# Reordering the routing groups, one V product and the routed down products in a two-block transformer kernel

**Trace summary.** How to read it: one execution, slowest core, us unless ns; L and a number is a source line. 1 busy time by engine, 2 the same in 40 slices (tenths; PEclk the granted TensorE clock), 3 DMA queues, 4 the chain that set the end, 5 groups by cost and what they waited for, 6 DMA issues and landing times.

```text
span 157.7 us, 4274 instructions
## 1 busy us (share of the span) xinstructions
PE 141.8 (90%) x1554; PEld 99.8 (63%) x1554; DVE 111.9 (71%) x319; ACT 92.7 (59%) x211; POOL 80.6 (51%) x99
## 2 busy tenths in 40 slices
PE   7669899999989896999999899879999889989992
PEld 2155367777764444899999855346677567534792
DVE  0499987889687888295655338689999995629371
ACT  3177988986824461345565143687778596577520
POOL 7186976664668547316676704358886621300000
PEclk9999999999999999789999999999999999999999
DMA  5999999996612002655430031000000000000012
GB/s 125 296 413 411 312 261 242 250 238 127 154 34 56 29 24 67 124 113 96 89 60 16 5 92 47 0 0 4 0 4 2 4 0 0 4 0 0 0 49 84
DMA packets 21077, 15.11 MB, mean 96 GB/s; under 512 B 4773, under 2 KB 19623, under 8 KB 20802
## 3 DMA queue, kind: packets, MB, share of 16 engines
q1 hardware_dynamic: 19746, 13.26, 34.2%
q0 software_dynamic: 736, 1.07, 2.2%
q10 hardware_dynamic: 576, 0.53, 1.0%
HBM read 7.87 MB, written 6.91 MB: 94 GB/s over the span
## 4 chain that ended last, share of the span: by engine, by line
PE 51%; DVE 16%; ACT 12%; issue 10%; DMA 6%; POOL 2%; POOLq 0%; SPq 0%; ACTq 0%; DVEq 0%
PE pair L1098 22%; PE bank L1098 22%; PE bank L1191 4%; DMA xr<-x_in 3%; ACT big L599 3%; DVE Sa L816 2%; ACT Pe L594 2%; DVE Sa L793 2%; ACT xn L496 2%; DMA sorted_rows<-xs,slot 1%; DVE big L1002 1%; DMA big<-sorted_rows 1%; POOL rstd L339 1%; PE pair L1465 1%; DVE st L749 1%
## 5 line engine op out<-in xcount | busy, mean ns | idle before, releaser
L365 POOL TENSOR_TENSOR Sx<-Sa,mx 128x512 f32<-128x512 f32 x21 | 22.0, 1047 | 13.4 <-DVE mx L818 6.6
L339 POOL TENSOR_TENSOR rstd<-ve,nhalf 128x2 f32<-128x2 f32 x16 | 11.7, 730 | 24.6 <-DVE ve L757 24.4
L594 ACT ACTIVATE Pe<-Sx 128x512 f32<-128x512 f32 x32 | 19.7, 632 | 2.7 <-POOL Sx L365 1.9
L455 POOL DMA_INDIRECT routed_rows<-big x15 | 14.6, 973 | 11.7 <-ACT big L708 6.2
L599 ACT ACTIVATE big<-bank 128x512 f32<-128x512 f32 x32 | 18.0, 595 | 4.3 <-PE bank L1191 4.2
L1191 PE MATMUL bank<-cst,Pe 128*128 128x128 f32 x128 | 18.4, 279 | 1.1 <-ACT Pe L594 0.9
L1191 PEld LDWEIGHTS bank<-cst,Pe 128*128 128x128 f32 x128 | 14.0, 140 | 6.8 <-ACT Pe L594 3.6
L1098 PE MATMUL bank<-Vx,big 128*64 128x18 f32 x448 | 15.6, 212 | 2.0 <-ACT big L599 2.0
L1098 PEld LDWEIGHTS bank<-Vx,big 128*64 128x64 f32 x448 | 14.2, 138 | 4.9 <-ACT big L599 4.7
L1045 DVE SCALAR_TENSOR_TENSOR Sx<-Sa,pair 128x256 f32<-128x256 f32 x15 | 6.3, 421 | 10.1 <-ACT Sa L704 10.0
L496 ACT ACTIVATE xn<-xr,nmr,rstd 128x128 f32<-128x128 f32 x22 | 9.9, 487 | 5.4 <-DVE nmr L763 5.3
(11 more groups left out here) (177 smaller groups left out, 316.4 us busy)
## 6 DMA issues: line engine op xcount, KB each, us to landing
sorted_rows<-empty SPq DMA_DIRECT2D x1, 4752.0 KB, 30.0
wgu<-rgu SPq DMA_DIRECT2D x1, 2048.0 KB, 11.0
wdn<-rdn SPq DMA_DIRECT2D x1, 1024.0 KB, 13.5
big<-sorted_rows SPq DMA_DIRECT2D x15, 66.0 KB, 2.1
ctxT<-ctx_in SPq DMA_DIRECT2D x2, 256.0 KB, 4.5
xr<-x_in SPq DMA_DIRECT2D x2, 256.0 KB, 5.2
wf<-ffn SPq DMA_DIRECT2D x1, 512.0 KB, 4.5
Kx<-KT SPq DMA_DIRECT2D x16, 32.0 KB
```

Source lines behind the costliest of these rows:

```text
L339: pool.tensor_tensor(rstd[:, w], ve[:, w], nhalf[:, w], ALU.pow).then_inc(s_pow, 1)
L365: pool.tensor_tensor(Sx[:, hh, :].rearrange("p (h k) -> p h k", h=HH), Sa[:, (2, n % 2)[hh], :].rearrange("p (h k) -> p h k", h=HH), last_ ...
L455: pool.indirect_dma_start(out=y_dram, out_offset=bass.IndirectOffsetOnAxis(ap=XS.bitcast(U32)[:, j, D:D + 1], axis=0), in_=ys[:, j, :], in ...
L594: act.activation(Pe[:, u % 3, :], Sx[:, hh, :], ACT.Exp).then_inc(s_exp, 1)
```

**Timings so far.**

| | before |
|---|---|
| median of 3 runs | 160.45 us |
| lowest, highest | 159.57, 161.05 us |
| profiled execution, its own time | 159.56 us |
| its span | 157.7 us |
| mean granted TensorE clock | 0.988 |
| busy: PE / DVE / ACT / POOL | 141.8 / 111.9 / 92.7 / 80.6 us |
| chain that ended last | PE 51%, DVE 16%, ACT 12%, issue 10%, DMA 6%, POOL 2% |

**Computes.**

```python
def L0_ffn(x, gate_w, shared_gate, shared_up, shared_down, r_gate, r_up, r_down):
    shared_out = swiglu(x, shared_gate, shared_up, shared_down)      # 128 -> 256 -> 128
    logits = x @ gate_w.T                                            # 8 experts
    top_id, score = argmax(logits), sigmoid(max(logits))
    xs = x * score[:, None]
    routed = sum over e of swiglu(where(top_id == e, xs, 0), r_gate[e], r_up[e], r_down[e])
    return shared_out + routed

x = x + tanh(g_xattn[0]) * L0_xattn(layernorm(x), ctx)
x = x + tanh(g_ffn[0])   * L0_ffn(layernorm(x))
x = x + tanh(g_xattn[1]) * L1_xattn(layernorm(x), ctx, bias, mask)   # k = ctx @ w_k.T, v = ctx @ w_v.T
x = x + tanh(g_ffn[1])   * L1_ffn(layernorm(x))
```

**Modification.** It moves work within the programs of the engines:

- VectorE: the last group's `pick` and `place` stand ahead of the shared part's step 1; step 0 is done in one piece behind the third group's; `place(1)` moves into the statistics of the last piece.
- TensorE: in the same stretch, the shared part's products, the layer-1 K products, transpositions, logits and ranks take another order, with five more products on zeros.
- ScalarE normalises piece 3 ahead of the shared part's second tanh; GpSimd computes its `rstd` ahead of the third scatter.
- `v_proj(1, 0)` and its two copies stand ahead of the routed loop, whose first transposition waits for the copies (they read the same bank).
- In the loop, down of tile j-2 instead of j-3 is done in iteration j.
- The sync engine reads the table of overflow rows after it has issued the first eight loads.
- Behind the loop, `v_proj(1, 1)` follows the low-rank product at once, ScalarE copies the first half of its result ahead of the gather load that it issues, and the products on zeros lie otherwise.

```diff
+        CLOSE = 0
+        def down_tiles(j):
+            return [w for w in range(SLOT_TILES) if j == w + (3 if w < CLOSE else 2)]
@@ sync @@
-            sp.wait_ge(s_row, 1)
-            first = table(row0, (ROW_TILES - 1) * P, mybir.EngineType.SP)
             sp.wait_ge(d_scat, 16 * TILES)
             for j in range(E):
                 sp.dma_start(XS[:, j, :], xs_dram[j * T:j * T + P, :]).then_inc(d_xs[j], 16)
+            sp.wait_ge(s_row, 1)
+            first = table(row0, (ROW_TILES - 1) * P, mybir.EngineType.SP)
@@ gpsimd @@
             scale_rows(1)
+            rstd_of(1, 3)
...
             scatter(2)
-            rstd_of(1, 3)
             scatter(3)
@@ scalar @@
                     shared_tanh(0)
                     score_tanh(2)
-                    shared_tanh(1)
                     normalise(q, 3)
                     xnT_evac(q, 3)
+                    shared_tanh(1)
                     score_tanh(3)
...
+            for e in range(2):
+                v_evac(1, 0, e)
             for j in range(SLOT_TILES + 3):
...
-                if j >= 3:
-                    w = j - 3
+                for w in down_tiles(j):
                     act.wait_ge(s_y, w + 1)
                     act.activation(ys[:, w, :], bank[6 + w % 2][:, 0:D], ACT.Copy).then_inc(s_ys, 1)
-            for c in range(CH):
-                for e in range(2):
-                    v_evac(1, c, e)
-                if c == 0:
-                    act.wait_ge(d_yscat, 16 * SLOT_TILES)
-                    act.dma_start(yg[:, 1, :], y_dram[P:2 * P, :]).then_inc(d_yg[0], 16)
+            v_evac(1, 1, 0)
+            act.wait_ge(d_yscat, 16 * SLOT_TILES)
+            act.dma_start(yg[:, 1, :], y_dram[P:2 * P, :]).then_inc(d_yg[0], 16)
+            v_evac(1, 1, 1)
@@ vector @@
-                    place(1)
-                    out_stats(0, 3)
-                    step(0, (0,))
+                    out_stats(0, 3, lambda: place(1))
                     pick(2)
-                    sum_groups(3)
                     mean_rstd(q, 3)
                     place(2)
+                    sum_groups(3)
                     scale_rows(2)
-                    step(0, (1,))
-                    step(1)
+                    step(0)
                     pick(3)
                     place(3)
+                    step(1)
                     tile_table()
@@ tensor, attention(0) @@
-                if layer == 1:
-                    keep_warm(1, 2)
+                if layer == 0:
+                    pe.wait_ge(s_slot, 1)
+                keep_warm(1, 2)
                 o_transpose(layer, 6)
                 o_transpose(layer, 7)
                 if layer == 0:
                     logits(1)
+                    keep_warm(1, 1)
                     out_proj(0, 6)
                     out_proj(0, 7)
                     step(0, (0,))
                     ranks(1)
+                    keep_warm(1, 2)
+                    xn_transpose(q, 2)
                     step(0, (1,))
-                    xn_transpose(q, 2)
+                    logits(2)
                     step(1, (0,))
-                    logits(2)
+                    ranks(2)
                     step(1, (1,))
-                    ranks(2)
+                    xn_transpose(q, 3)
                     k_proj(1, (0,))
-                    xn_transpose(q, 3)
+                    logits(3)
                     k_proj(1, (1,))
-                    logits(3)
-                    step(2, (0,))
                     ranks(3)
-                    step(2, (1,))
+                    step(2)
                     step(3)
                     shared_down(0)
@@ tensor, routed loop @@
+            v_proj(1, 0)
             keep_warm(2, 3)
...
             for j in range(SLOT_TILES + 3):
                 if j < SLOT_TILES:
                     pe.wait_ge(d_xs[j], 16)
+                    if j == 0:
+                        pe.wait_ge(s_ve, CH + 1)
...
-                if j >= 3:
-                    routed_down(j - 3)
+                for w in down_tiles(j):
+                    routed_down(w)
             shared_down(1)
-            v_proj(1, 0)
             pe.wait_ge(s_shr, CH)
             pe.wait_ge(d_lora, 16)
             mm(bank[4][:, :], lor[:, 0:D], lor[:, D:D + F1]).then_inc(s_wl, 1)
-            keep_warm(5, 4)
             v_proj(1, 1)
             keep_warm(5, 4)
-            pe.wait_ge(s_ys, SLOT_TILES)
-            keep_warm(6, 3)
             pe.wait_ge(s_ve, 2 * CH)
+            keep_warm(5, 4)
             for n in range(POURED):
                 for hh in range(2):
                     pour_bias(n, hh)
+            pe.wait_ge(s_ys, SLOT_TILES)
+            pe.wait_ge(s_ve_, stat_count(2, 0))
             keep_warm(6, 3)
             pe.wait_ge(s_pow, stat_count(2, 0))
-            keep_warm(6, 3)
+            keep_warm(6, 2)
             xn_transpose(2, 0)
```

More of the change, by code:

```diff
@@ L844, in add_out, with out_stats @@
                                          op0=ALU.mult, op1=ALU.add).then_inc(s_res, 1)
-            def out_stats(layer, a):
+            def out_stats(layer, a, between=None):
                 dve.wait_ge(s_res, (0, RES_L1)[layer] + a + 1)
-                stats(2 * layer + 1, a)
+                stats(2 * layer + 1, a, between)
             def pick(g):
```

**After the run.** The kernel now needs 2.1% more time.

| | before | after |
|---|---|---|
| median, all runs of the comparison | 161.15 us (10 runs) | 163.48 us (10 runs) |
| profiled execution, its own time | 159.56 us | 163.67 us |
| its span | 157.7 us | 161.7 us |

The ratio of the changed kernel to the kernel before is 1.0213, 95% interval 1.0158 to 1.0268: slower, by some 3.4 us (0.0213 x 161.15). The profiled execution of before is one of its quick ones (159.56 us against a median of 161.15), so the 4.0 us between the two spans are somewhat more than the medians show; what follows reads where they arise. The change adds lines, so the same instruction has another line number (L1098 is now L1100).

A forecast was written before the change was run, and what follows sets the result against it. It took a chain from last scatter to loop end as the bound, TensorE pacing the steady loop at 1.45 us a tile. 0.9 + 1.4 + 0.25 = +2.55 us gave 163.0, shaded to 162.6 us, range 159.6 to 164.4.

The forecast's parts named there:

- The terms: Whole kernel: loop start +0.9 us, loop +1.4 us, behind the loop +0.25 us, together +2.55 us.
- The loop starts later: Ahead of the loop: V's product and copies delay first copy and gate product to 64.75 from 63.84 us, +0.9 us.
- The sooner routing: Routing: the last group's pick ahead of step 1 brings its rows about 0.35 us sooner, without reaching the loop.
- The other outcome it weighed: Start 0.35 us sooner, pace of 1.45 us held, recovered clock gains 1.6 us: 158.5 us; over 1% faster given 0.13.
- The pace: Routed loop: down one step sooner makes two tiles take 3.18 us, 1.59 us a tile instead of 1.45.
- The clock: Loop start: V's product fills TensorE's idle time, so gate loads of tiles 1 and 2 avoid reduced clock (1.58, not 0.97 us).
- Behind the loop: After the loop: ScalarE's gather load waits for a V copy, spare products on zeros absorb nearly all: +0.25 us.

**Why the prediction was right in direction and too small.**

The main cause: ScalarE issues one of the two gather loads for the first residual, and the change puts V's copy ahead of it. That copy waits for a chain through TensorE and VectorE (shared down product, its residual, low-rank product, V's second product), so the load went out at 94.71 us although the scattered rows had landed by 92.93, when the sync engine issued the other one. With the load put back ahead of the copy, and nothing else, the kernel took 160.63 us instead of 163.48, the median of the kernel before (ratio 1.0023, 0.9983 to 1.0063). With that move alone put into the kernel before, it took 163.61 us beside 160.59 (ratio 1.0152, 1.0042 to 1.0262).

It is not the only cost. In executions with a mean granted clock of 0.998 to 1.0 the changed kernel took 162.86 to 163.29 us, the same with the load put back 160.44 to 160.84, and the kernel before 158.79 to 159.25 (its lowest time beside the changed kernel was 158.72). So at full clock, by the medians of these groups (163.24, 160.62 and 159.06 us), 2.6 of 4.2 us go with the load, and 1.6 us stay. The median of the kernel before hides these 1.6 us, because most of its executions ran at a reduced clock in part. The later end of the loop is the likely source of what stays, but with the down products put back as well the best times were no better (160.42 to 160.87 us), so how it divides stays open.

- **Forecast.** 162.6 us, slower. Measured: 163.48, slower, ratio 1.0213. Direction and range held; the forecast of 2.15 us over the then known 160.45 compares with about 3.4 us. The terms had given 2.55 us, of which 0.4 was then taken off; the terms were nearer.
- **The loop starts later (+0.9 us, because V's product and its copies stand ahead of it).** Right, +0.71 us. The terms named for it add up to 64.58 us and not to the 64.75 it gave (61.5 + 1.1 + 1.28 + 0.7), which is +0.74. The sooner routing (0.6 us at the first load of a tile) did not reach the loop, as said. The other outcome it weighed, 158.5 us, wanted V's copies done before the tiles land; they ended at 63.74 us, and the first transposition waited 0.78 us for them.
- **The pace (1.59 us a tile instead of 1.45, by the 2.62 us from gate/up to down).** Right: 1.58 us, and the 2.62 us did not change. From the first gate/up loads to the last it was +0.95 us instead of +1.4: +1.49 from tile 3 to tile 14, less 0.54 on the first three tiles, whose loads no longer run at the reduced clock. With the down products alone one step later again the kernel took 162.00 us, 1.48 less than the changed one; with this part alone in the kernel before, the last down product came 1.88 us later.
- **The clock.** Forecast: the slow gate/up loads of tiles 1 and 2 (1.58 and 1.83 us before) would run at full clock, since V's product fills TensorE's idle time ahead of the loop. The trace shows 0.97 us for both, with 0.78 us of idle time instead of 1.56, and it was in the sum. One execution of the old order showed 0.97 us too, after 1.46 us of idle time, so this gain isn't there every time.
- **Behind the loop (+0.25 us). This is the step that failed.** It said that ScalarE's load would wait for a V copy, but that spare products on zeros absorb nearly all of that. The wait was seen; its size was not. From the last down loads to the first residual it took 8.78 us instead of 6.93, +1.85 us. The products on zeros only hide this for the first pair's transposition, which came 0.6 us later against the last down product. They can't hide it for the other pairs: VectorE does the four residuals one behind the other, 1.4 to 1.9 us apart, and ScalarE's copy for the second Q came 3.13 us later than before. Then TensorE idled for 1.57 us and its clock fell in the profiled execution, to a mean of 0.79 and 0.78 in two stretches of 4 us where before it was 1.00. All of this together: the span is 4.0 us longer, of which 1.66 had arisen by the end of the loop and 2.3 behind it, where 0.25 were forecast. The clock is the smaller part: of the ten executions three kept a mean clock of 0.998 to 1.0 and took 162.86 to 163.29 us, six had 0.989 or 0.990 and took 163.19 to 164.56 us, and one had 0.969 and took 166.93 us.
- **Why the loop's delay counted in full.** Once the load hangs on V's copy, it hangs on the last down product. The last scatter does not to the same degree. GpSimd ran behind with its scatters: before the change the last one started 1.60 us after ScalarE had finished the copy that it sends (90.00 and 88.40), with the change 0.76 us (90.83 and 90.07). So it starts 0.83 us later (90.83 against 90.00) although the last down product is 1.66 us later. With the load first, the first residual is only 0.79 us later than before (95.09 against 94.30).
- **The landing.** ScalarE's load took 3.08 us instead of 2.2, and 3.4 us where the kernel before was made to issue it late, some 0.9 us of the residual's delay of 3.5 us. In both, three loads of 128 KB by the sync engine had been issued ahead of this one of 64 KB, while the sync engine's own of 64 KB, issued ahead of them, landed in 1.8 and 1.9 us. The Trainium skill, page "DMA: Bandwidth & Descriptors", section "Issuing engines are not separate DMA queues", says that loads issued by different engines share the same 16 DMA engines. These times fit that as far as they go. That this sharing is the cause was not tested by itself, and one issued at the same moment as its pair, ahead of the three, once took 4.0 us too, which stays open.

**What to carry to other kernels.**

A wait placed ahead of a DMA issue in an engine's program delays the transfer, however short the issue itself is: when an instruction is moved ahead of an issue, ask what that instruction waits for, and not how long it takes. Here the copy took 0.60 us and the load went out 1.78 us after the sync engine's. Follow a delay to every consumer, in each engine's order: here the filler work hid most of it for the first consumer only, and the four pieces done one behind the other passed it on nearly whole (3.51 us at the first residual, 3.13 at the copy for the second Q). In a software pipeline, moving a consumer one step closer is free only if the latency between them, plus what stands behind it in the same engine's order, fits into two periods: here 2.62 + 0.56 = 3.18 us did not fit into 2 x 1.45, and a tile took 1.58 us.

When two kernels lose clock in different shares of their executions, compare their times at equal granted clock as well as their medians: here medians 0.2% apart hid 1.6 us.

**What the runs showed of the hardware.**

The clock cost changed its place. With V's product ahead of the loop, TensorE's idle time there shrank from 1.56 to 0.78 us, and the reduced clock at 63 to 71 us did not show again in any of the five traces of kernels with that order. The idle time does not settle it alone: with 1.46 us of it and the old order, one trace kept the full clock there. The late load then made a new idle time of 1.57 us ahead of the second Q's product. In all four profiled executions whose first residual began 3.1 us or more behind ScalarE's load (the changed kernel, the kernel before with the load late, and the changed kernel with the down products put back, with and without the load) this idle time was 1.57 to 1.58 us, and the granted clock was reduced behind it, to between 0.69 and 0.81 over 104 to 108 us. With the load alone put back the idle time was 0.72 us and the clock 1.00 over 104 to 112 us, as in the kernel before. The fall isn't certain either: three of ten executions of the changed kernel had a mean clock of 0.998 to 1.0. The page "TensorE: Matmul & The Clock Gate" of the Trainium skill, Part 1, says that the gate has two settings only, half and full rate. The traces agree: eight weight loads that take 0.97 us at full clock took 1.83 us at worst, the clock was 0.50 over a whole stretch of 4 us (108 to 112 us, with the down products put back), and 0.79 can be read as the mean of a stretch that holds both.

The same pair of gather loads, issued within 0.01 us of each other, let the residual start 2.2 us later in the kernel before and with the load alone put back, and 4.0 us later with the down products put back as well; in all three the sync engine's landed in 1.9 us, so the difference lies in ScalarE's. No run here tells why.
